# Layer 2 linear attention in a decoder kernel: unpadded heads, masked queries, transposed outputs, work of two groups interleaved

**Profiler page.** The page is one execution under the profiler, slowest core; times in us unless marked ns, Lnnn a source line. Parts: engine busy times, 40 slices in busy tenths (PEclk is TensorE's granted clock), DMA queues, the critical chain, the costliest instruction groups (busy, mean ns, idle before and its releaser), DMA issues.

```text
span 1895.5 us, 25747 instructions
## 1 busy us (share of the span) xinstructions
PE 1313.0 (69%) x9034; PEld 904.9 (48%) x9046; DVE 1237.1 (65%) x3013; ACT 776.4 (41%) x1413; POOL 160.4 (8%) x131
## 2 busy tenths in 40 slices
PE   5899889833799999899423889898788920001565
PEld 2555545522488888455222677555564410001344
DVE  2555468878566666578687544587575449995446
ACT  1444346732354544266443322366443314431222
POOL 2111011100000000121111000111000000000001
PEclk7888779966899999799765877799999965555678
DMA  3000300000000000000000000000000320001000
GB/s 109 12 12 12 136 7 12 1 1 0 1 1 1 1 1 7 6 12 7 1 0 0 1 0 0 6 13 1 1 0 0 90 54 1 0 0 50 11 6 22
DMA packets 28802, 28.33 MB, mean 15 GB/s; under 512 B 12192, under 2 KB 23456, under 8 KB 27808
## 3 DMA queue, kind: packets, MB, share of 16 engines
q1 hardware_dynamic: 28704, 27.02, 4.7%
HBM read 20.46 MB, written 6.55 MB: 14 GB/s over the span
## 4 chain that ended last, share of the span: by engine, by line
PE 47%; issue 21%; DVE 19%; ACT 7%; POOL 2%; DVEq 2%; DMA 1%; SPq 1%; POOLq 0%; ACTq 0%
PE PSA L986 3%; PE PSA L833 3%; PE PSA L823 3%; PE PSA L1141 2%; PE PSA L1222 2%; PE PSA L673 2%; DVE BIG L2368 2%; PE PSA L679 2%; PE PSA L656 2%; PE PSA L1158 2%; PE PSA L1003 2%; PE PSA L966 2%; ACT BIG L1421 2%; PE PSA L940 2%; PE PSA L952 2%
## 5 line engine op out<-in xcount | busy, mean ns | idle before, releaser
L1249 PE MATMUL PSA<-W,TMP 128*128 128x128 f32 x32 | 8.3, 441 | 215.3 <-DVE TMP L2390 215.3
L1428 ACT ACTIVATE QK<-PSA 128x512 f32<-128x512 f32 x192 | 104.7, 595 | 109.8 <-PE PSA L833 109.8
L519 POOL TENSOR_TENSOR RSTD<-VEPS,HALF 128x4 f32<-128x4 f32 x50 | 50.8, 1016 | 1031.0 <-DVE VEPS L1728 1031.0
L1847 DVE TENSOR_TENSOR BIG<-PSA,MX 128x1024 f32<-128x1024 f32 x96 | 117.5, 1224 | 10.6 <-PE PSA L833 7.6
L823 PE MATMUL PSA<-BIG 32*128 32x512 f32 x384 | 113.6, 681 | 14.7 <-DVE BIG L1847 13.6
L1843 DVE TENSOR_REDUCE MX<-PSA 128x8 f32<-128x1024 f32 x96 | 116.7, 1216 | 5.4 <-PE PSA L823 4.8
L1421 ACT ACTIVATE BIG<-BIG 128x1024 f32<-128x1024 f32 x96 | 101.8, 1060 | 25.2 <-DVE BIG L1847 25.2
L833 PE MATMUL PSA<-K,BIG 128*128 128x128 f32 x768 | 106.6, 284 | 6.4 <-ACT BIG L1421 4.8
L1249 PEld LDWEIGHTS PSA<-W,TMP 128*128 128x128 f32 x32 | 7.1, 328 | 216.5 <-DVE TMP L2390 216.5
L833 PEld LDWEIGHTS PSA<-K,BIG 128*128 128x128 f32 x768 | 90.3, 146 | 39.4 <-ACT BIG L1421 27.8
L1104 PE MATMUL PSA<-K,BIG 128*128 128x128 f32 x128 | 32.1, 418 | 108.5 <-DVE BIG L2081 108.5
(11 more groups left out here) (370 smaller groups left out, 3297.5 us busy)
## 6 DMA issues: line engine op xcount, KB each, us to landing
CTX<-in_ctx_t SPq DMA_DIRECT2D x16, 256.0 KB, 3.0
W<-in_w SPq DMA_DIRECT2D x1, 2048.0 KB, 7.2
W<-in_w SPq DMA_DIRECT2D x1, 1412.0 KB, 12.3
ROWS<-in_rows SPq DMA_DIRECT2D x1, 1232.0 KB, 8.6
scratch_q<-TMP SPq DMA_DIRECT2D x4, 256.0 KB, 2.0
W<-scratch_q SPq DMA_DIRECT2D x64, 16.0 KB
W<-in_w SPq DMA_DIRECT2D x2, 512.0 KB, 10.9
scratch_q<-BIG SPq DMA_DIRECT2D x4, 256.0 KB, 2.3
```

The costliest lines, as they stand in the source:

```text
L519: pool.tensor_tensor(RSTD[:, 0, :], VEPS[:, 0, :], HALF[:], ALU.pow).then_inc(ln_rstd.sem, 1)
L1428: act.activation(PT[:, m % 2, c, :], PS[4 + c], ACT.Copy).then_inc(p_ready.sem, 1)
L1847: dve.tensor_tensor(tile(PH[:, m % 2, :], 8), s, last(high, P), ALU.subtract).then_inc(shifted.sem, 1)
```

**Timings so far.**

| | us |
|---|---|
| median of 3 runs | 1901.65 (1899.64 to 1901.89) |
| profiled execution, its own time | 1897.23 |
| profiled execution, span | 1895.5 |
| PE busy | 1313.0 (69%) |
| DVE busy | 1237.1 (65%) |
| ACT busy | 776.4 (41%) |
| chain that ended last, by engine | PE 47%, issue 21%, DVE 19%, ACT 7% |

**Reference program.**

```
q = split(x @ Wq.T); k = split(x @ Wk.T); v = split(x @ Wv.T)     # 8 heads of 16
q = _apply_rope(q, cos, sin); k = _apply_rope(k, cos, sin)
beta = 0.85 + (0.999 - 0.85) * sigmoid(x @ Wbeta.T + bbeta)
alpha = sigmoid(x @ Walpha.T + balpha)
state = state * beta_t + alpha_t * (k_t outer v_t);  o_t = q_t @ state    # for each token
x = x + out.reshape(B, L, D) @ Wo.T + bo
```

**Patch.** Queries and keys keep 16 rows a head, so one 128-column projection each does. Two heads share a strip of 32 rows; the queries are copied twice, each copy with the other head's rows multiplied by 0 (`lane16`), and a score matmul takes 32 rows of keys as weights against 256 columns (two masked copies of 128 queries). A DVE mask now covers 1024 columns, the masked scores of four heads. The product has the values as weights (32 columns, of which 16 are zero) and the scores as moving data, and two heads add up in one strip of 32 output rows, so that the outputs come out transposed already. The decay is made in that layout too: the log betas, repeated 16 times a head, are weights against `tri`. The loop is unrolled, and the projections, rotation, gates and decays of the next group are issued between the units of the current one; the output projection and the addition to X of a group are issued in the units of the next. ACT no longer copies keys into blocks; it copies values and gates from PSUM and makes the masked queries. A memset in an earlier stage covers 2048 columns where it covered 8192.

The diff, cut to its core; the three `linear_attention` functions are those of PE, ACT and DVE in this order, with their old bodies (printed above) left out:

```
-    ("L2a", [("q", 256), ("qs", 256), ("k", 256), ("ks", 256), ("v", 128), ("gates", 16), ("o", 128)]),
+    ("L2a", [("q", 128), ("qs", 128), ("k", 128), ("ks", 128), ("v", 128), ("gates", 16), ("o", 128)]),
...
-        KD = BIG[:, 0:8192].rearrange("p (u j t) -> p u j t", u=16, j=4)
+        KR = QK[:, 0:2, :]
+        QM = QK[:, 2:6, :].rearrange("p (n r) t -> p n r t", n=2)
+        QR, SWAPPED = QK[:, 6, :], QK[:, 7, :]
+        PRL = BIG[:, 0:2048].rearrange("p (n c) -> p n c", n=2)
+        VP = BIG[:, 2048:4096].rearrange("p (n i h c) -> p n i h c", n=2, i=GB, h=8)
+        ET = BIG[:, 4096:5120].rearrange("p (n t) -> p n t", n=2)
+        LB = BIG[:, 5120:5632]
+        VG = BIG[:, 5632:6208].rearrange("p (i c) -> p i c", i=GB)
...
-                    pool.memset(BIG[:, 0:8192], 0.0).then_inc(kd_zero, 1)
+                    pool.memset(BIG[:, 2048:4096], 0.0).then_inc(vp_zero, 1)
...
+            def linear_attention(p):
+                def values(g):
+                    pe.wait_ge(xnt_ready.sem, xnt_ready.at(p, g - 1))
+                    if g:
+                        pe.wait_ge(decay_ready.sem, decay_ready.at(p, g - 1, 1))
+                    for i in range(GB):
+                        mm = pe.matmul(PS[5 + 2 * (i // 2)][:, tok(i % 2, 144)], XNT[:, tok(i)], w(f"{p}.v", 0, 144), start=True, stop=True)
+                    mm.then_inc(values_psum.sem, 1)
+                def keys(g):
+                    if g:
+                        pe.wait_ge(proj_taken.sem, proj_taken.at(p, g - 1, 3))
+                    if g >= 2:
+                        pe.wait_ge(x_updated.sem, x_updated.at(p, g - 2))
+                    pe.matmul(PS[6], w(f"{p}.k"), XNT[:], start=True, stop=True).then_inc(proj_psum.sem, 1)
+                    pe.wait_ge(values_ready.sem, values_ready.at(p, g))
+                    pe.matmul(PS[5], w(f"{p}.ks"), XNT[:], start=True, stop=True).then_inc(proj_psum.sem, 1)
+                def queries(g):
+                    pe.matmul(PS[7], w(f"{p}.q"), XNT[:], start=True, stop=True).then_inc(proj_psum.sem, 1)
+                    pe.wait_ge(proj_taken.sem, proj_taken.at(p, g, 0))
+                    pe.matmul(PS[6], w(f"{p}.qs"), XNT[:], start=True, stop=True).then_inc(proj_psum.sem, 1)
+                def decays(g):
+                    pe.wait_ge(lnbeta_ready.sem, lnbeta_ready.at(p, g))
+                    pe.wait_ge(proj_taken.sem, proj_taken.at(p, g, 1))
+                    pe.matmul(PS[5][:, 0:32], const("tri"), SG[:, 3, 0:32], start=True, stop=True).then_inc(decay_psum.sem, 1)
+                    pe.wait_ge(proj_taken.sem, proj_taken.at(p, g, 2))
+                    for i in range(GB):
+                        mm = pe.matmul(PS[7][:, tok(i)], LB[:, tok(i)], const("tri"), start=True, stop=True)
+                    mm.then_inc(decay_psum.sem, 1)
+                def next_xnt(event):
+                    pe.wait_ge(decay_ready.sem, decay_ready.at(p, event))
+                    pe.wait_ge(xn_ready.sem, xn_ready.at(p, event))
+                    for i in range(GB):
+                        mm = pe.transpose(PS[5][:, tok(i)], XN[:, i, :], ident)
+                    mm.then_inc(xnt_psum.sem, 1)
+                def scores(m):
+                    it, i, half = m // 8, m // 2 % GB, m % 2
+                    if m % 8 == 0:
+                        pe.wait_ge(proj_ready.sem, proj_ready.at(p, it))
+                        pe.wait_ge(q_ready.sem, q_ready.at(p, it))
+                    if m >= 2:
+                        pe.wait_ge(p_ready.sem, p_ready.at(p, 0, m - 2))
+                    for n in range(2):
+                        r = strip_of(2 * half + n)
+                        mm = pe.matmul(PS[2 * half + n][:, 0:256], KR[r, it % 2, tok(i)], QM[r, it % 2, :, tok(i)], start=True, stop=True)
                     mm.then_inc(s2_psum.sem, 1)
...
+                def product(n):
+                    it, i = n // GB, n % GB
+                    pe.wait_ge(p_ready.sem, p_ready.at(p, 0, 2 * n + 1))
+                    if i == 0:
+                        pe.wait_ge(vp_ready.sem, vp_ready.at(p, it))
+                        if it:
+                            pe.wait_ge(ot_ready.sem, ot_ready.at(p, it - 1))
+                    for r in range(2):
+                        for j in range(4):
+                            mm = pe.matmul(PS[4][strip_of(j), tok(i)], VP[:, it % 2, i, 2 * j + r, :], PRL[:, n % 2, tok(2 * j + r)],
+                                           start=r == 0, stop=r == 1, skip_group_check=True)
+                    mm.then_inc(pv_done.sem, 1)
+                def project(it):
+                    pe.wait_ge(ot_ready.sem, ot_ready.at(p, it))
+                    pe.wait_ge(proj_taken.sem, proj_taken.at(p, min(it + 1, GROUPS - 1), 3))
+                    if it == GROUPS - 1:
+                        pe.wait_ge(x_updated.sem, x_updated.at(p, it - 1))
+                    for i in range(GB):
+                        mm = pe.matmul(PS[6][:, tok(i)], OT[:, tok(i)], w(f"{p}.o"), start=True, stop=True)
+                    mm.then_inc(y_psum.sem, 1)
+                values(0)
+                keys(0)
+                queries(0)
+                decays(0)
                 scores(0)
...
+                for m in range(GROUPS * 8):
+                    it, e = m // 8, m % 8
+                    more = it + 1 < GROUPS
+                    if m + 1 < GROUPS * 8:
+                        scores(m + 1)
+                    if e % 2 == 0 and m:
+                        product(m // 2 - 1)
+                    if e == 0:
+                        next_xnt(it)
+                    if e == 1 and it:
+                        project(it - 1)
+                    if e == 2 and more:
+                        values(it + 1)
+                    if e == 3 and more:
+                        keys(it + 1)
+                    if e == 4 and more:
+                        queries(it + 1)
+                    if e == 6 and more:
+                        decays(it + 1)
+                product(GROUPS * GB - 1)
+                project(GROUPS - 1)
...
+            def linear_attention(p):
+                def prepare(g):
+                    act.wait_ge(values_psum.sem, values_psum.at(p, g))
+                    if g:
+                        act.wait_ge(vp_ready.sem, vp_ready.at(p, g - 1))
+                    for n in range(2):
+                        ins = act.activation(VG[:, 2 * n:2 * n + 2, :].rearrange("p i c -> p (i c)"), PS[5 + 2 * n][:, 0:288], ACT.Copy)
+                    ins.then_inc(values_ready.sem, 1)
+                    act.wait_ge(gates_biased.sem, gates_biased.at(p, g))
+                    act.activation(SG[:, 1, :], SG[:, 0, :], ACT.Exp, scale=-1.0).then_inc(gates_exp.sem, 1)
+                    act.wait_ge(beta_ready.sem, beta_ready.at(p, g))
+                    act.activation(SG[:, 3, 0:32], SG[:, 2, 0:32], ACT.Ln)
+                    act.activation(LB.rearrange("p (u d) -> p u d", u=32), last(SG[:, 2, 0:32], 16), ACT.Ln).then_inc(lnbeta_ready.sem, 1)
+                    act.wait_ge(proj_ready.sem, proj_ready.at(p, g, 1))
+                    for r in range(2):
+                        ins = act.activation(QM[:, g % 2, r, :], QR, ACT.Copy, scale=col("lane16", r))
+                    ins.then_inc(q_ready.sem, 1)
+                    act.wait_ge(decay_psum.sem, decay_psum.at(p, g))
+                    act.activation(SG[:, 5, 0:32], PS[5][:, 0:32], ACT.Exp, scale=-1.0).then_inc(decay_ready.sem, 1)
+                    act.wait_ge(decay_psum.sem, decay_psum.at(p, g, 1))
+                    act.activation(ET[:, g % 2, :], PS[7], ACT.Exp).then_inc(decay_ready.sem, 1)
+                prepare(0)
+                for it in range(GROUPS):
+                    act.wait_ge(xnt_psum.sem, xnt_psum.at(p, it))
+                    act.activation(XNT[:], PS[5], ACT.Copy).then_inc(xnt_ready.sem, 1)
+                    if it + 1 < GROUPS:
+                        prepare(it + 1)
...
+            def linear_attention(p):
+                def biased(g):
+                    dve.wait_ge(values_ready.sem, values_ready.at(p, g))
+                    dve.tensor_tensor(tile(SG[:, 0, :]), VG[:, :, P:144], mid(row("L2a.gates")), ALU.add).then_inc(gates_biased.sem, 1)
+                def betas(g):
+                    dve.wait_ge(gates_exp.sem, gates_exp.at(p, g))
+                    dve.tensor_scalar(SG[:, 1, :], SG[:, 1, :], 1.0, None, ALU.add)
+                    dve.drain()
+                    dve.reciprocal(SG[:, 6, :], SG[:, 1, :])
+                    dve.drain()
+                    dve.tensor_scalar(tile(SG[:, 2, 0:32]), tile(SG[:, 6, :])[:, :, 0:8], 0.999 - 0.85, 0.85, ALU.mult, ALU.add).then_inc(beta_ready.sem, 1)
+                def rotated(g, n, dst):
+                    bank, swapped = ((6, 5), (7, 6))[n]
+                    if n and g:
+                        dve.wait_ge(q_ready.sem, q_ready.at(p, g - 1))
+                    dve.wait_ge(proj_psum.sem, proj_psum.at(p, g, 2 * n))
```

(137 more changed lines are left out.)

17 lines of the change are left out of this document (7 added, 10 removed).

**Outcome.** The edit saved 3.7% of the run time.

The changed kernel took 1828.98 us (median of 4, 1828.12 to 1833.48) against 1901.28 us before (median of 4): a ratio of 0.9626, 95% interval 0.9609 to 0.9643, 72.3 us less. The profiled executions differ by 67.7 us (spans 1827.8 and 1895.5 us).

What follows compares the result with a forecast made beforehand. DVE was to limit the changed stage: 12 us first preparation, 94 us of groups (4 x 25 less 6), 5 us tail and 6 us held-up units, 117 us in place of 162. Forecast 1857 us, range 1844 to 1873 us.

Steps and rivals of the forecast that it cites:

- the shorter memset on the idle engine: In an earlier stage: the memset cut from 8192 to 2048 columns was to bring nothing.
- a mask "of 1024 columns at 1.23 us": DVE in the changed stage: eight masks a group, each 1024 columns at 1.23 us, 9.8 us a group.
- the groups at 25 us: Changed stage: four groups, each 22 us of DVE work, 25 us with semaphores and drains.
- less only 6 us for the last: Last group of the changed stage: 6 us shorter because it prepares nothing, leaving 94 us for four groups.
- 6 us for held-up units: Units of the changed stage: PE issues in order and holds some up, 6 us in the sum.
- The first preparation: Start of the changed stage: the first group's preparation, which nothing hides, 12 us.
- the end: End of the changed stage: a tail of 5 us after the four groups.
- DVE as the limit of a group: Each group: DVE busy 22 us; PE an estimated 15 us at full clock, near 25 us at the lower.
- Overlap of small tiles: PE's 32-column products overlap like 32-row records elsewhere, two to three at a time; without overlap, at low clock, about 1920 us.
- The clock: PE in the changed stage: full or lower clock, an estimated 15 or near 25 us of load a group.

**Why the prediction was wrong.**

**The outcome.** The kernel before took 1901.3 us, the changed one 1829.0 us; I forecast 1857 us, within 1844 to 1873. The direction and the place (all in the layer 2 attention, 161.9 to 93.2 us, where 117 were forecast) were right, and so, as far as it can be seen, was the worth of the shorter memset on the idle engine, nothing: the stage starts 1.2 us earlier, but over runs with the same code ahead of it the start varies from 1035.8 to 1041.7 us. The gain was 72.3 us and not 45.

**The main cause of the gain** is that the product takes the values as weights in place of the masked scores. With that alone turned back the kernel took 1869.4 us, 40.5 us more than the changed one, and the product 49.2 us of PE in place of 12.9 us. Before, each head of each sequence loaded a full 128x128 block of scores to move 16 value columns through it. About half of the 40.5 us is PE work: at the full clock a sequence's product took 1.96 us turned back and 0.65 us as changed, by estimate 21 us for 16 sequences. The rest goes with the granted clock, which fell from 0.74 to 0.60 in the stage. The kernel before had 0.74 too, so not all of the 40.5 us can be counted into its 72.3. Straight from the two traces, the product's PE time fell by 28.3 us (41.2 to 12.9), the scores' by 22.5 us (47.8 to 25.3), all of PE's by 62.4 us.

Moving the next group's preparation back behind the units cost 10.6 us (1839.5 us), doubling the projections again 6.4 us (1835.3 us, from executions 10 us apart), and the three together 51.9 us (1880.9 us). The other 20 us up to the kernel before lie in what no run turned back: the block copies of the keys (16.7 us of ACT), the output transposes and their copy, the serial end of each group, the old form of the scores.

**The first step that failed: a mask "of 1024 columns at 1.23 us".** A mask covers four heads of 128 queries, 512 columns from two banks, as before; it took 0.69 us. Eight masks a group are 5.5 and not 9.8 us, which takes 17 us out of the forecast's 117 us of stage. With each mask done twice, near the 1.23 us I wrote, the kernel took 1843.6 us, 14.6 us more, but only 7.3 us of that stood in the stage of the profiled execution. So the run gives the mis-sized mask between a quarter and half of the miss of 28 us.

**The second: the groups at 25 us, less only 6 us for the last, plus 6 us for held-up units.** That made 100 us of groups; they took 78.5 us (23.5, 22.8, 21.2 and 11.0). The group that prepares nothing is 11.4 us shorter than the mean of the others, not 6, though by the forecast's own terms some 10 us of a group's DVE work were preparation. The 6 us for held-up units were not needed on top: PE stood idle for 7.8 of the 78.5 us in all. The first preparation (12 us forecast, 11.3 measured) was sized well; the end took 3.5 us and not 5.

**The third: DVE as the limit of a group.** It was forecast to be busy 22 us a group, and was 15.2 to 15.6 us in the three that prepare and 6.4 in the last. PE was the busier engine in every group (20.6, 20.7, 18.7 and 10.8 us) and in the stage (81.3 of 93.2 us, DVE 62.2). But what an engine's work costs is not read from busy shares alone: 17.7 us more of masks made the stage 7.3 us longer, with PE waiting 11.9 us for them, and at least 13.8 us more of projections made the kernel 6.4 us longer by the medians, and left the stage as long as it was (93.2 us, clock 0.87) in the profiled execution.

**Overlap of small tiles** happened and was not what the gain rests on. At the full clock a sequence's eight matmuls took 0.65 us on 32 columns of the array each, and 2.05 us made over all 128 columns. The forecast read the overlap from records whose durations sum to two or three times the busy time. That is a weak sign of it: full-array records of 128 columns sum to over twice their busy time as well (256 of mean 290 ns in 34.3 us), those of 512 columns to 1.3 times (64 of mean 702 ns in 35.3 us). With that wide product the kernel took 1825.2 us, no slower. With the scores over all 128 rows in place of 32-row strips it took 1815.1 us, 13.8 us faster.

**The clock** was treated as a thing given, full or low. Here it went with the form of the matmuls: 0.74 in the stage as changed, 0.94 with the wide product, 0.98 with full-row scores, 0.60 with scores as weights. The wide product and the one with scores as weights cost nearly the same at the full clock (2.05 and 1.96 us a sequence), and the kernels are 44 us apart (1825.2 and 1869.4 us).

**Two places of the Trainium skill bear on this.** The Trainium skill, page "TensorEngine Tiling (Array Packing)", section "Performance Considerations", advises for a narrow moving operand to swap the stationary and the streaming one and to tile the columns. The trace agrees with the swap (40.5 us of loss without it); the tiling brought no time (1825.2 us without it). The Trainium skill, page "TensorE: Matmul & The Clock Gate", section "Part 1: The HAM clock gate", says that a clock gate passes half or all of the pulses by how busy the PE has been. The two levels are in the traces; but in the last group PE was busy 10.81 of 11.04 us at a clock of 0.54, so the busy time of the profile does not tell which level is granted.

**What stays open.** How much of the 13.8 us of the full-row scores is the clock by activity and how much the changed data; the run with one more full-array matmul in each unit, its data unchanged, shows only that activity alone lifts the clock to 0.91, at no cost in time (1825.3 us). The same holds for the wide product and for the scores as weights, whose outputs differ from the reference's too. What the old form of the scores cost in time is open as well: no run put it back.

**What to carry to other kernels.**

When one operand of a matmul is narrow (16 columns here) and the other fresh for each product, make the narrow one the weights and move the wide one: that was worth more (40.5 us) than the overlap between groups (10.6 us). Read an operation's columns from its access pattern, and take its time from the row of that shape, before summing a stage. Read the granted clock of the stage for each form of the matmuls: two forms with nearly the same PE time at the full clock (1.96 and 2.05 us) gave kernels 44 us apart by the clock that went with them. Before an added cost is read from the difference of two kernels, see in the trace whether it stands in the stage that was changed.

**What the runs showed of the hardware.**

- PE can be busy all the time at half clock: 26.24 of 26.25 us at 0.54 in the second group's units before, 10.81 of 11.04 us at 0.54 in the last group after.
- More work on the array did not make it slower: 64 records more (22.4 us of PE) took the stage's clock from 0.74 to 0.91; the stage took 91.3 us and not 93.2, the kernel 1825.3 us and not 1829.0.
- Full-row scores took 7.6 us more of PE themselves, but the stage's PE time fell by 8.1 us and the stage by 13.2 us, at 0.98.
- With 256 records of 128x128 weight loads in the product, the stage took 131.0 us with 16 moving columns (0.60) and 90.3 us with 128 (0.94); at the full clock a sequence's product took 1.96 and 2.05 us.
- Record durations that sum to more than the busy time are a weak sign of tiles that overlap: 256 full-array records of 128 columns and mean 290 ns (74 us in sum) filled 34.3 us.
